# A transformer block on one core: narrower score matmuls, element-wise work moved from VectorE and ScalarE to GpSimd, projection in one column block

## The edit

The score matmuls read the 24 or 25 rows of one head straight from the stacked q and k, so qz and kz, their fills and their waits go, and neighbouring matmuls take different heads (other rows). The order of chunk and head is turned round in the exponentials and the value products, which are now released chunk by chunk. GpSimd takes over from VectorE the weighted sum of the two expert outputs of a row, the normalisation of the attention input, and the split of q and k in high and low parts (q and k with their bias now go to a float32 tile first). The output projection adds its low weight part in the same 128 columns, so ScalarE no longer copies a second block, and the output bias is added by VectorE instead of GpSimd. TensorE gets matmuls whose result nobody reads, before attention and in its first turns (c < 0).

```diff
@@ -93,8 +93,6 @@
...
         stack = sb("stack", [P, 4096], f32r)
         xn_v = sb("xn_v", [P, TILES * D])
-        qz = sb("qz", [P, NB, S], f32r)
-        kz = sb("kz", [P, NB, S], f32r)
         xT_split = sb("xT_split", [P, 512], f32r)
         w_small = sb("w_small", [P, 4 * D + E])
...
@@ -178,7 +180,7 @@
...
         y_out = big[:, 3072:3328].rearrange("p (r c) -> p r c", r=2)
         y_all = big[:, 4096:8192].rearrange("p (n k d) -> p n k d", n=TILES, k=2)
-        prob = big[:, :].rearrange("p (a b c s) -> p a b c s", a=2, b=NB, c=2)
+        prob = big[:, :].rearrange("p (c b s) -> p c b s", c=NC, b=NB)
         hT_h = stack[:, 0:1024].rearrange("p (r c) -> p r c", r=2)
         hT_l = stack[:, 1024:2048].rearrange("p (r c) -> p r c", r=2)
...
@@ -377,20 +379,12 @@
...
                              qk_hop[c % 2].rearrange("k p s -> p k s")).then_inc(a_stacked[r], 16)
-            def fill_qz(it, c, b):
-
-                n = tile_no(it, c)
-
-                wait(sp, a_s, n * 16 + NC * b - 12)
-                sp.dma_start(qz[32 * b:32 * b + KROWS, b, :].bitcast(f32), qk_hop[c % 2, 0, 32 * b:32 * b + KROWS, :])\
-                    .then_inc(a_qz[b], 16)
-
             def max_write(it, c):
+                sp.wait_ge(a_negm, tile_no(it, c) + 1)
                 if it is not None or c > 0:
                     sp.wait_ge(a_mrow[(c - 1) % 4], quarter_no(it, c - 1) * 64 + 64)
-                sp.wait_ge(a_negm, tile_no(it, c) + 1)
                 sp.dma_start(max_hop, neg_m[:, :].bitcast(f32)).then_inc(a_mhop, 16)
@@ -420,8 +414,6 @@
...
             def turn(it, c):
                 ok = lambda n: it is not None or 0 <= n < TILES
-                if ok(c + 2):
-                    fill_qz(it, c + 2, 3)
                 if ok(c + 5):
                     results(it, c + 5)
@@ -434,13 +426,8 @@
...
                 if ok(c - 1):
                     out_write(it, c - 1)
-                if ok(c + 3):
-                    fill_qz(it, c + 3, 0)
-                    fill_qz(it, c + 3, 1)
                 if ok(c - 1):
                     out_read(it, c - 1)
-                if ok(c + 3):
-                    fill_qz(it, c + 3, 2)
             results(None, 0)
...
@@ -561,7 +548,7 @@
...
                 pool.wait_ge(w_lo_dve, len(LO_DVE))
             else:
-                pool.wait_ge(a_pv, 2 * TILES)
+                pool.wait_ge(a_pv, NC * TILES)
             ahead = RING - 3
             copy_index(None, 0)
@@ -581,6 +568,36 @@
...
             pool.memset(v_st[:, :, :, :, :], 1.0).then_inc(v_ones, 1)
+            def row_of(t, n):
+                return t[:, ds(n, 1), :].rearrange("p a d -> p (a d)")
+
+            def combined(it, c):
+
+                n, r = tile_no(it, c), c % 2
+                w = row_of(wts, n)
+                pool.wait_ge(ffn[0].gathered[r], half_no(it, c) * 16 + 16)
+                for k in range(2):
+                    ins = pool.tensor_tensor(out=yw[:, k, :], in0=yg[:, r, k, :], in1=w[:, k:k + 1].to_broadcast([P, D]),
+                                             op=ALU.mult)
+                ins.then_inc(a_yw, 1)
+                wait_apart(pool, a_yw, n + 1, const_ready)
+                pool.tensor_tensor(out=yw[:, 0, :], in0=yw[:, 0, :], in1=yw[:, 1, :], op=ALU.add).then_inc(a_ys, 1)
+                wait_apart(pool, a_ys, n + 1, const_ready)
+                pool.tensor_tensor(out=row_of(x_sb, n), in0=row_of(x_sb, n), in1=yw[:, 0, :], op=ALU.add)\
+                    .then_inc(ffn[0].combined, 1)
+
+            def xn(it, c):
+
+                n = tile_no(it, c)
+                wait_apart(pool, a_rstd, n + 1, const_ready)
+                pool.tensor_tensor(out=xc[:, :], in0=row_of(x_sb, n), in1=mv[:, TILES, 0:1].to_broadcast([P, D]),
+                                   op=ALU.subtract).then_inc(a_xc, 1)
+                wait_apart(pool, a_xc, n + 1, const_ready)
+
+                wait(pool, a_xT, n - 1)
+                pool.tensor_tensor(out=xn_t[:, c % 2, :], in0=xc[:, :], in1=rs[:, TILES, 3:4].to_broadcast([P, D]),
+                                   op=ALU.mult).then_inc(a_xn, 1)
+
             def rest(it, c):
@@ -615,13 +632,24 @@
...
                     .then_inc(a_xal, 1)
+            def qk_split(it, c):
+
+                n = tile_no(it, c)
+                wait(pool, a_qkf, n + 1)
+
+                if not isinstance(n, int) or n > 0:
+                    wait_apart(pool, a_hop, n * 96, const_ready)
+                pool.tensor_tensor(out=qk_hl[:, :, 0, :], in0=qk_f[:, :, :],
+                                   in1=zero[:, :].unsqueeze(2).to_broadcast([P, 2, P]), op=ALU.add).then_inc(a_qkh, 1)
+                wait_apart(pool, a_qkh, n + 1, const_ready)
+                pool.tensor_tensor(out=qk_hl[:, :, 1, :], in0=qk_f[:, :, :], in1=qk_hl[:, :, 0, :].bitcast(f32),
+                                   op=ALU.subtract).then_inc(a_qkl, 1)
+
             def residual(it, c):
...
                 pool.wait_ge(a_oA, n + 1)
                 xt = x_sb[:, ds(n, 1), :].rearrange("p a d -> p (a d)")
-                pool.tensor_tensor(out=oA[:, :], in0=oA[:, :], in1=bo_sb[:, :], op=ALU.add).then_inc(a_ob, 1)
-                pool.wait_ge(a_ob, n + 1)
                 pool.tensor_tensor(out=xt, in0=xt, in1=oA[:, :], op=ALU.add).then_inc(a_x, 1)
@@ -632,11 +660,14 @@
...
                     vals_lo(it, c - 2)
                 if ok(c + 4):
+                    combined(it, c + 4)
                     rest(it, c + 4)
+                    xn(it, c + 4)
                 if ok(c - 2):
                     residual(it, c - 2)
                 if ok(c + 4):
                     xa_lo(it, c + 4)
+                    qk_split(it, c + 4)
             for_turns(pool, turn)
@@ -724,21 +755,12 @@
...
             def exps(it, c, k):
-                n, cp, b = tile_no(it, c), k // NB, k % NB
+                n, ch, pair = tile_no(it, c), k // 2, k % 2
                 act.wait_ge(a_st, n * 8 + k + 1)
-                wait(act, a_pv, n * 2 + cp - 1)
-                act.activation(prob[:, cp, b, :, :].rearrange("p c s -> p (c s)"), ST[k % 2][:, :], ACT.Exp,
+                wait(act, a_pv, n * NC + ch - 3)
+                act.activation(prob[:, ch, 2 * pair:2 * pair + 2, :].rearrange("p b s -> p (b s)"), ST[k % 2][:, :], ACT.Exp,
                                scale=HD ** -0.5).then_inc(a_exp, 1)
-
-            def fill_kz(it, c, b):
-
-                n, r = tile_no(it, c), c % 4
-                act.wait_ge(a_stacked[r], quarter_no(it, c) * 16 + 16)
-
-                wait(act, a_st, n * 8 + b - 3)
-                rows = slice(32 * b, 32 * b + KROWS + 1)
-                act.activation(kz[rows, b, :], k_st(r)[rows, :].bitcast(f32), ACT.Copy).then_inc(a_kz, 1)
             def negm(it, c):
@@ -762,16 +784,16 @@
...
                 act.wait_ge(a_qk, n + 1)
-                wait(act, a_hop, n * 96)
+                wait(act, a_qkl, n)
                 for k in range(2):
-                    ins = act.activation(qk_hl[:, k, 0, :], MISC[:, P * (k + 1):P * (k + 2)], ACT.Identity,
+                    ins = act.activation(qk_f[:, k, :], MISC[:, P * (k + 1):P * (k + 2)], ACT.Identity,
                                          bias=bqk_sb[:, k:k + 1])
-                ins.then_inc(a_qkh, 1)
+                ins.then_inc(a_qkf, 1)
             def o_evac(it, c):
                 n = tile_no(it, c)
-                act.wait_ge(a_pv, n * 2 + 2)
+                act.wait_ge(a_pv, n * NC + NC)
                 wait(act, a_ohop, n * 16)
@@ -783,14 +805,6 @@
...
                 wait(act, a_op, n)
                 act.activation(vh[:, 0, :], vals[:, :], ACT.Copy).then_inc(a_vh, 1)
-
-            def op_evac(it, c):
-
-                n = tile_no(it, c)
-                act.wait_ge(a_op, n + 1)
-
-                wait(act, a_oA, n)
-                act.activation(oB[:, :], PVB[:, P:2 * P], ACT.Copy).then_inc(a_oB, 1)
             def turn(it, c):
@@ -805,16 +819,10 @@
...
                     if ok(c):
                         exps(it, c, k)
-                    if k < 2 and ok(c):
-                        fill_kz(it, c, k + 2)
-                    if 4 <= k < 6 and ok(c + 1):
-                        fill_kz(it, c + 1, k - 4)
                     if k == 1 and ok(c - 2):
                         vals_hi(it, c - 2)
                     if k == 2 and ok(c - 1):
                         o_evac(it, c - 1)
-                    if k == 3 and ok(c - 2):
-                        op_evac(it, c - 2)
             for_turns(act, turn)
@@ -1007,10 +1015,6 @@
...
         def attention_dve(dve, st):
-            def combined(it, c, k):
-
-                combine(dve, 0, tile_no(it, c), half_no(it, c) + 1, c % 2, k)
-
             def stats(it, c):
                 n = tile_no(it, c)
@@ -1020,24 +1024,6 @@
...
                 dve.bn_aggr(mv[:, TILES, :], st6[:, TILES, :]).then_inc(a_stats, 1)
-            def xn(it, c):
-
-                n = tile_no(it, c)
-                dve.wait_ge(a_rstd, n + 1)
```

(128 more changed lines are left out.)

## What the kernel has to compute

```python
def attn(x, Wqkv, bqkv, Wo, bo):                 # 16 heads of width 8
    qkv = (x @ Wqkv.T + bqkv).reshape(B, H, S, 3 * hd)
    q, k, v = jnp.split(qkv, 3, axis=-1)
    scores = jnp.einsum('bhsd,bhtd->bhst', q, k) * (1.0 / math.sqrt(hd))
    vals = jnp.einsum('bhst,bhtd->bhsd', jax.nn.softmax(scores, axis=-1), v)
    return vals.reshape(B, S, D) @ Wo.T + bo

def ffn(h, W_gate, We_gate, We_in, We_out):      # 8 experts of width 512, top 2
    topw, topi = jax.lax.top_k(softmax(h @ W_gate), 2)
    w = one_hot_sum(topi, topw / topw.sum(-1, keepdims=True))
    return sum(silu(h @ Wg) * (h @ Wi) @ Wo * w[:, e] for e, (Wg, Wi, Wo) in experts)

x = x + 0.5 * ffn(layernorm(x))
x = x + attn(layernorm(x))
x = x + 0.5 * ffn(layernorm(x))
```

## The kernel as it stood

| | before |
|---|---|
| median of 3 runs | 673.61 us (673.45 to 676.0) |
| span of the profiled execution | 674.1 us |
| PE busy | 528.2 us, 78% |
| DVE busy | 451.7 us, 67% |
| ACT busy | 359.5 us, 53% |
| POOL busy | 307.1 us, 46% |
| attention, in the span | about 200 to 485 us |

### Its profile

How to read it: one execution, slowest core, us unless ns; L and a number is a source line. 1 busy time by engine, 2 the same in 40 slices (tenths; PEclk the granted TensorE clock), 3 DMA queues, 4 the chain that set the end, 5 groups by cost and what they waited for, 6 DMA issues and landing times.

```text
span 674.1 us, 12777 instructions
## 1 busy us (share of the span) xinstructions
PE 528.2 (78%) x3440; PEld 364.6 (54%) x3441; DVE 451.7 (67%) x979; ACT 359.5 (53%) x675; POOL 307.1 (46%) x658
## 2 busy tenths in 40 slices
PE   0601699999943899999999999998631599999960
PEld 0501588888842454445444544442331488888860
DVE  4699366666632888888888888881338466566645
ACT  1350355555521137888888888889410255555530
POOL 4373588888842112222222233111320478888840
PEclk9999999999985559999999999999855599999995
DMA  8660011111113343544455444410121011111106
GB/s 270 209 196 1 24 44 47 44 46 44 47 37 87 80 89 83 130 116 102 111 114 116 99 105 118 113 37 24 49 81 44 24 37 48 42 44 47 43 32 187
DMA packets 110375, 54.07 MB, mean 80 GB/s; under 512 B 72896, under 2 KB 96832, under 8 KB 110336
## 3 DMA queue, kind: packets, MB, share of 16 engines
q1 hardware_dynamic: 105216, 43.10, 25.3%
q0 software_dynamic: 5120, 10.50, 5.3%
HBM read 30.89 MB, written 22.68 MB: 79 GB/s over the span
## 4 chain that ended last, share of the span: by engine, by line
PE 52%; DVE 21%; issue 8%; POOL 8%; DMA 6%; ACT 3%; SPq 1%; POOLq 0%; DVEq 0%; ACTq 0%
PE S L1223 10%; PE PVB L1251 8%; PE MISC L1203 8%; DVE mx L1057 6%; PE ST L1236 4%; PE ST L1195 4%; POOL big L544 3%; PE S L1187 2%; PE S L1189 2%; PE ST L1189 2%; PE S L1188 2%; PE ST L1187 2%; PE ST L1188 2%; POOL y_tok L554 2%; DMA big<-x_tok,row_now 2%
## 5 line engine op out<-in xcount | busy, mean ns | idle before, releaser
L1057 DVE TENSOR_REDUCE mx<-S 128x1 f32<-128x512 f32 x256 | 170.9, 683 | 34.4 <-PE S L1223 32.6
L731 ACT ACTIVATE big<-ST 128x1024 f32<-128x1024 f32 x128 | 130.4, 1021 | 26.0 <-PE ST L1236 24.2
L1223 PE MATMUL S<-stack,qz 128*128 128x512 f32 x256 | 123.7, 491 | 8.1 <-DVE mx L1057 3.0
L1203 PE MATMUL MISC<-w_exp,stack 128*128 x640 | 95.8, 292 | 2.7 <-DVE big L1006 2.7
L997 DVE TENSOR_TENSOR big<-ST,big 128x512 f32<-128x512 f32 x80 | 55.3, 692 | 61.3 <-ACT big L703 46.1
L1223 PEld LDWEIGHTS S<-stack,qz 128*128 128x128 f32 x256 | 51.9, 204 | 78.5 <-DVE mx L1057 47.5
L544 POOL DMA_INDIRECT big<-x_tok,row_now x80 | 80.3, 1004 | 13.6 <-issue 13.6
L554 POOL DMA_INDIRECT y_tok<-big,row_now x80 | 79.9, 999 | 12.6 <-issue 9.7
L1203 PEld LDWEIGHTS MISC<-w_exp,stack 128*128 128x128 f32 x640 | 81.2, 189 | 3.5 <-issue 3.5
L1236 PE MATMUL ST<-stack,kz 128*128 128x512 f32 x256 | 82.5, 405 | 0.6 <-ACT big L731 0.2
L1000 DVE TENSOR_TENSOR stack<-ST,stack 128x512 fp32r<-128x512 f32 x80 | 55.4, 692 | 25.2 <-ACT stack L707 25.2
(11 more groups left out here) (164 smaller groups left out, 869.6 us busy)
## 6 DMA issues: line engine op xcount, KB each, us to landing
stack<-qk_hop SPq DMA_DIRECT2D x16, 512.0 KB, 4.0
qk_hop<-qk_hl SPq DMA_DIRECT2D x96, 64.0 KB, 2.0
big<-in_w_gate_up SPq DMA_DIRECT2D x8, 512.0 KB, 5.0
x_tok<-xn_v SPq DMA_DIRECT2D x4, 1024.0 KB, 6.8
att_hop<-o_sb SPq DMA_DIRECT2D x16, 256.0 KB, 4.2
qz<-qk_hop SPq DMA_DIRECT2D x64, 48.0 KB
big<-in_w_down SPq DMA_DIRECT2D x8, 256.0 KB, 5.4
yg<-y_tok SPq DMA_DIRECT2D x16, 128.0 KB, 2.2
```

The lines of the kernel that those rows point to most:

```text
L731: act.activation(prob[:, cp, b, :, :].rearrange("p c s -> p (c s)"), ST[k % 2][:, :], ACT.Exp, scale=HD ** -0.5).then_inc(a_exp, 1)
L1057: dve.tensor_reduce(mx[:, c % 2, u:u + 1], SB[u % 2][:, :], X, ALU.max).then_inc(a_max, 1)
L1203: ins = pe.matmul(y_p, src[:, r, P * k:P * (k + 1)], flat[:, ds(w_down + (2048 + 256 * k), 2 * D)], start=(k == 0 and part == 0), stop=(k ...
L1223: pe.matmul(SB[u % 2][:, :], qz[:, b, P * ch:P * (ch + 1)], k_st(r), start=True, stop=True).then_inc(a_s, 1)
```

## Timing with the edit

Slower: a run takes 14.7% more time than it did.

| | before | after |
|---|---|---|
| median | 673.62 us | 774.24 us (769.68 to 777.4) |
| ratio, 95% interval | | 1.1465 (1.1432 to 1.1499) |
| span of the profiled execution | 674.1 us | 775.7 us |
| mean granted TensorE clock | 0.911 | 0.755 |

The account below looks back on a forecast made before the run. No engine was full; engines pass tiles in program order, and a serial ring through GpSimd was taken to set 14.3 us turns. Middle -7, first chain +3, ramp -5, end -4 sum to -13 us: 661 us, range 648 to 677.

Parts of the forecast that it names:

- 12 turns x -0.6 = -7 us: Middle of attention: each of 12 turns falls from 14.92 to 14.3 us, -7 us in all.
- its tail: Middle of attention, slower kernel: half clock from idle TensorE, or longer GpSimd work; 16 us turns, about 681 us; slower 0.16.
- Neighbouring 24-row matmuls may overlap: Score matmuls on TensorE: different array rows may run together, shortening the 0.23 us from one start to the next.
- The turn of 12.5 us: Middle of attention: removed work and overlapping matmuls alone would bring a turn down to about 12.5 us.
- GpSimd takes back most of the gain: Middle of attention: operations added on GpSimd leave a turn at 14.3 us, where the gains alone gave about 12.5.
- a ring of work and waits: Middle of attention: serial loop from sum through q/k split to the next tile's work, 13.5 to 15 us a turn.
- GpSimd's own work: Each attention tile: ten or so added GpSimd operations at 0.46 us each, about 5 us.
- Two ramp turns at full clock thanks to the unread matmuls, -5 us: Ramp: two turns formerly at 0.50 clock run at full clock, bound by the maxima, 2 x -2.5 = -5 us.
- The first tile's serial chain, +3 us: Start of the stage: the first tile's serial chain gets about 3 us longer.
- The end of the stage, -4 us: Last four turns: no sum or split on GpSimd and no kz, -4 us.

## Review

### Why the prediction was wrong

The forecast was 661 us, from a gain of 13 us: turns (the work of one tile of attention) of 14.3 us instead of 14.92, a faster ramp (the first turns, while the pipeline fills) and a faster end. The kernel took 774.24 us, 100.6 us more than before.

**The step that failed: the sum took every middle turn at full clock, 12 turns x -0.6 = -7 us.** The 11 middle turns took 20.7 us each instead of 14.95, +63.0 us together, at a granted clock of 0.50 in six of them and 0.58 to 0.68 on average in the other five, where it had been 1.00.

**Main cause: with score matmuls of 24 rows TensorE loses its clock.** With them alone in the kernel before, the time went from 674.58 to 748.44 us, three quarters of the loss. A turn at clock 0.50 took 22.04 us against 14.92 us at 1.00. Filling that kernel with 16 matmuls a turn whose result nobody reads (unread matmuls) gave clock 0.50 and 820.9 us when they had 24 rows, and mostly 1.00 and 733.46 us when they had 128, at the same number of columns. Nothing else differs between these two kernels, so the rows of the matmuls decided the clock here, by themselves or through the overlap that narrow ones allow. Idleness did not: in the 24-row case TensorE was busy for 24.70 of 24.91 us. The Trainium skill, page "TensorE: Matmul & The Clock Gate", section "HAM oscillation — how this bites in real kernels", puts the fall of the clock down to idle gaps between matmuls; by that rule a turn in which TensorE stood still for 0.21 us has no reason to be at half clock, and the measurement says otherwise.

**The prediction named this only as its tail.** Its sentence on the other side said that overlapped 24-row matmuls might leave TensorE so idle that the clock falls to half. The event was right, the reason only half (idleness was not needed), and the price was far too small: turns of 16 us, 12 x 1.1 us more, 681 us in all. Measured, a turn of the kernel after grew by 5.7 us on average and by 7.4 us where the clock was 0.50 throughout, because everything else on TensorE pays too: eight value matmuls went from 1.07 to 1.94 us. The trace of before had the warning: in its ramp, VectorE and TensorE were occupied (4.83 of 5 us for PE) with full 128-row matmuls and the clock was 0.50 all the same. A kernel that then takes all its score matmuls from 128 rows to 24 should have been priced at half clock too.

**"Neighbouring 24-row matmuls may overlap" held.** Four of them start within 0.01 us, and the next full-array matmul 0.43 us after them at full clock and 0.72 us at half. The Trainium skill, page "TensorE: Matmul & The Clock Gate", section "Part 3: Packing small matmuls — row/col tiling", says that such matmuls run concurrently; the trace agrees. The turn of 12.5 us that was forecast from it and the removed work, without the waits of GpSimd, was not measured: no run had the narrow scores at full clock without unread matmuls, and estimates from the runs lie between 13 us (VectorE's own 12.91 us of work in a turn) and 14.3 us.

**"GpSimd takes back most of the gain", in a ring of work and waits of 13.5 to 15 us taken as 14.3 us: right in kind, too small.** With the work moved to GpSimd and the wide scores kept, at full clock, a turn took 17.26 us and the kernel 703.65 us, 29.1 us more than before. GpSimd's own work was less than forecast: it grew by 3.3 us a turn (3.96 to 7.27 us), not 5. What the sum left out are waits in program order: GpSimd stands 2.61 us for ScalarE's copy of vals before it may begin the sum of the next tile, VectorE stands 2.32 us for that sum in front of the statistics, and TensorE behind VectorE's maxima. That these waits are the missing 3 us is a reading of the trace; no run removed them alone, and that kernel still had the kz fills on ScalarE. In the kernel after this hardly shows: on top of the narrow scores the moved work added 2.7 us (748.44 to 751.18 us), since the turn that TensorE sets at the low clock is longer.

**"Two ramp turns at full clock thanks to the unread matmuls, -5 us": wrong in sign.** Without the unread matmuls the kernel after took 751.18 us, so they cost 23.1 us. In the ramp they alternate with 24-row matmuls: the clock is up when the first tile's maxima begin, drops after four matmuls, and then each matmul comes 0.72 us after the last; with 16 unread ones between the maxima, and some more round the projection, one such turn took 26.5 us at an average clock of 0.56, where without them it took 15.05 us at 0.50. I took them to raise the clock without asking what stood between them.

**The first tile's serial chain, +3 us, held** (+2.4 us). **The end of the stage, -4 us, didn't**: after the last of the 16 tiles had been prepared, 10.6 us were lost, with the clock between 0.50 and 0.84 where it had been 1.00. With the narrow scores alone the end was 13.0 us longer than before, with the moved work alone 0.3 us shorter.

**The parts:** narrow scores +73.9 us, GpSimd work on top of them +2.7, unread matmuls on top of both +23.1. They add up to 99.7 us by construction, since each is the step from one kernel to the next; the 1 us left of 100.6 is the difference of two measurements of the kernel before. The shares hold in this order: the GpSimd work that adds 2.7 us here cost 29.1 us where the scores were wide.

### What to carry to other kernels

Before matmuls are cut to a few rows of the array so that they can overlap, price the stage at half clock as well: here the turns became 20.5 us instead of 14.95, where estimates give 13 to 14.3 us had the clock stayed up. An engine that looks idle (GpSimd at 4 of 15 us) may still be the wrong place for work if its operations lie in a ring with the statistics and splits of the next tile; count the ring with the in-order wait of every engine that it passes. Matmuls that are only there to raise the clock need their own test: without them the same kernel was 23 us faster.

### What the runs showed of the hardware

- Turns in which TensorE was busy 24.70 of 24.91 us, with 48 matmuls of 512 columns on 24 or 25 rows in each, stayed at a granted clock of 0.50; with 16 of the 48 at 128 rows instead, five of 11 turns were at 1.00 throughout and none below 0.73 on average. Whether it is the rows alone or also the overlap that counts, and how, was not separated: unread matmuls of 24 rows start together with score matmuls of other rows, those of 128 rows do not.
- More narrow matmuls lowered the clock: without unread ones six of 11 turns of the kernel with the narrow scores alone averaged 0.58 to 0.69; with 16 unread ones of 24 rows all were at 0.50.
- In the middle of the kernel after, turns at 0.50 throughout (22.3 us) alternate with turns in which the clock is 1.00 for a while (18.5 us). In the turn from 350.62 us it rose within a run of eight 128-row value matmuls (1.37 us for the eight) and fell within another one 7 us later (1.58 us); from 354 to 358 us, just before the fall, TensorE was busy for 2.52 of 4 us.
- Four overlapped 24-row matmuls delay a full-array matmul behind them by 0.43 us at full clock, 0.72 us at half; 128-row matmuls of the same columns follow each other in 0.23 us at full clock. The Trainium skill, page "TensorEngine Tiling (Array Packing)", section "Key Properties", says that a change of tiling mode drains TensorE; the longer steps agree with that, though no run shows that a drain is their cause.
